# Routing merged with the next image's projection, and one stage for all eight experts

**Profile.** One profiled execution on the slowest core, in us unless ns is written; L12 is line 12 of the kernel. 1 busy time (PEld: TensorE's weight loads), 2 busy tenths in 40 slices (PEclk: granted clock), 3 DMA queues, 4 the chain that ended last, 5 costly groups with the idle time before them and its releaser, 6 DMA issues. The chain is left out here.

```text
span 10146.1 us, 119518 instructions
## 1 busy us (share of the span) xinstructions
PE 7614.2 (75%) x42302; PEld 3675.8 (36%) x42302; DVE 6829.5 (67%) x12758; ACT 4582.0 (45%) x7390; POOL 3071.3 (30%) x2099
## 2 busy tenths in 40 slices
PE   5777778697777967777786977779677777869574
PEld 2352235323353233523353223532345233532353
DVE  5867686685866777676866858667775768668213
ACT  3534554354543635335543545336454355435321
POOL 4610173102810046101631028100551017310342
PEclk9987899788987989878997889879898789977797
DMA  2010000100001000100001000100001000010125
GB/s 87 1 48 1 13 17 1 48 1 20 10 23 26 1 29 1 48 1 15 15 1 48 1 26 1 32 16 1 23 1 48 1 11 10 1 48 1 29 58 181
DMA packets 144438, 239.38 MB, mean 24 GB/s; under 512 B 38340, under 2 KB 109807, under 8 KB 137297
## 3 DMA queue, kind: packets, MB, share of 16 engines
q1 hardware_dynamic: 108752, 198.01, 6.8%
q0 software_dynamic: 16512, 24.07, 0.8%
q10 hardware_dynamic: 18560, 9.44, 0.3%
HBM read 135.42 MB, written 122.68 MB: 25 GB/s over the span
## 5 line engine op out<-in xcount | busy, mean ns | idle before, releaser
L1723 DVE TENSOR_REDUCE l_attention_mx<-bank 128x1 f32<-128x512 f32 (+3 forms) x2880 | 1750.5, 658 | 522.0 <-PE bank L1570 256.4
L1666 ACT ACTIVATE l_attention_pr<-bank 128x1024 f32<-128x1024 f32 (+3 forms) x1856 | 1403.4, 798 | 940.0 <-PE bank L1587 932.4
L715 POOL TENSOR_TENSOR l_scan_hc<-l_scan_state,l_scan_cbc 128x960 f32<-128x960 f32 (+1 forms) x640 | 1357.1, 2137 | 142.6 <-DVE l_scan_state L692 136.6
L1570 PE MATMUL bank<-l_attention_K,l_attention_Q 48*128 48x512 f16 (+3 forms) x3200 | 1101.6, 409 | 77.8 <-DVE l_attention_mx L1723 58.3
L623 PE MATMUL bank<-l_scan_hc,cf 128*128 128x480 f32 (+1 forms) x2560 | 1138.4, 564 | 16.5 <-POOL l_scan_hc L715 16.5
L692 DVE TENSOR_TENSOR_SCAN l_scan_state<-bank,l_scan_end,l_scan_u 128x480 f32<-128x480 f32 (+1 forms) x1024 | 1120.1, 1148 | 7.2 <-ACT bank L660 7.2
L1689 POOL TENSOR_SCALAR_AFFINE_SELECT l_attention_pr<-l_attention_pr 128x256 f32<-128x256 f32 x576 | 232.9, 409 | 2614.9 <-ACT l_attention_pr L1666 2610.5
L1587 PE MATMUL bank<-l_attention_Q,l_attention_K 51*128 51x512 f16 (+3 forms) x3712 | 801.0, 350 | 63.3 <-DMA l_attention_Q<-l_attention_rows 35.7
L1601 PE MATMUL bank<-l_attention_pr,l_attention_V 128*32 128x512 f32 (+3 forms) x7424 | 834.8, 525 | 0.0
L639 ACT ACTIVATE l_scan_cbc<-bank 128x480 f32<-128x480 f32 (+1 forms) x640 | 355.4, 555 | 817.1 <-POOL l_scan_hc L715 622.2
L953 PEld LDWEIGHTS bank<-l_attention_V,l_attention_pr 128*128 128x128 f32 x5184 | 691.0, 194 | 54.6 <-ACT l_attention_pr L991 3.2
(11 more groups left out here) (348 smaller groups left out, 12559.4 us busy)
## 6 DMA issues: line engine op xcount, KB each, us to landing
dram_parts<-l_attention_hl SPq DMA_DIRECT2D x64, 576.0 KB, 10.7
l_attention_Q<-dram_parts SPq DMA_DIRECT2D x48, 576.0 KB, 7.2
l_attention_K<-dram_parts SPq DMA_DIRECT2D x48, 576.0 KB, 7.9
dram_y<-dram_zero SPq DMA_DIRECT2D x16, 1152.0 KB, 8.5
l_combine_y<-dram_y SPq DMA_DIRECT2D x8, 2304.0 KB, 17.9
dram_buf<-A SPq DMA_DIRECT2D x10, 1188.0 KB, 13.9
l_expert_xe<-dram_buf SPq DMA_DIRECT2D x48, 247.5 KB, 3.1
X<-in_x SPq DMA_DIRECT2D x16, 576.0 KB, 8.1
```

What stands on the lines that cost most here:

```text
L715: nc.gpsimd.tensor_tensor(hc[:, s % LAG, :, 0:w], state[:, s % LONG, :, 0:w], mid(cbc[:, s % RING, 0:w], NH2), ALU.mult).then_inc(z.hc_rdy, 1)
L1570: ins = nc.tensor.matmul(bank[:, b, a * n * P:(a + 1) * n * P], Q[at:at + ROWS, r, j * P:(j + 1) * P], K[at:at + ROWS, r, m0 * P:(m0 + n) ...
L1666: nc.scalar.activation(pr[:, at:at + 2, c0:c0 + w], bank[:, 2 * (e % 2):2 * (e % 2) + 2, c0:c0 + w], ACT.Exp).then_inc(z.p_rdy, 1)
L1723: nc.vector.tensor_reduce(mx[:, units[u][0], h0:h0 + 2 * nh - 1:2, j, m0 // GN], bank[:, first_bank((what, x)), 0:nh * n * P].rearrange("p ...
```

**Old kernel.**

| | us |
|---|---|
| median of 3 runs | 10158.1 (10137.52 to 10159.14) |
| profiled execution, its own time | 10147.81 |
| its span in the trace | 10146.1 |
| TensorE matmul busy | 7614.2 (75%) |
| VectorE busy | 6829.5 (67%) |
| ScalarE busy | 4582.0 (45%) |
| GpSimd busy | 3071.3 (30%) |
| first image: routing's first VectorE instruction | starts 1209.12 |
| second image: VectorE's last instruction of the projection | ends 1352.60 |
| second expert pair: its first load is issued | 9678.16 |
| third expert pair: the same | 9798.54 |
| combine: its first load is issued | 10039.57 |

**Task.**

```python
x = x + _L0_conv_ref(_gn(x), ...)          # xz = x @ W_in; xc = conv3x3(xh); xp = xc @ W_xproj
                                           # dt = softplus(...); scan; silu(z); W_out
x = _L1_conv_ref(x, ...)
t = _to_tokens(x)
t = t + _L2_attn_ref(_ln_t(t), ...)
t = t + _L2_ffn_ref(_ln_t(t))
t = t + _L3_attn_ref(_ln_t(t), ...)
t = t + _L3_ffn_ref(_ln_t(t), ...)

def _L3_ffn_ref(x, gate_w, w1, b1, w2, b2):            # E, K, F = 8, 2, 512
    N = Bx * Tx
    C = math.ceil(CAP_FACTOR * N / E)
    xf = x.reshape(N, Dx)
    probs = jax.nn.softmax(xf @ gate_w.T, axis=-1)
    topk_vals, topk_idx = jax.lax.top_k(probs, K)
    topk_vals = topk_vals / topk_vals.sum(-1, keepdims=True)
    flat_e = topk_idx.reshape(N * K)
    onehot = jax.nn.one_hot(flat_e, E, dtype=jnp.int32)
    pos = jnp.cumsum(onehot, axis=0)[jnp.arange(N * K), flat_e] - 1
    keep = pos < C
    pos_safe = jnp.where(keep, pos, C)
    buf = jnp.zeros((E, C + 1, Dx), x.dtype).at[flat_e, pos_safe].set(xf[token_ids])
    h = jax.nn.gelu(jnp.einsum('ecd,edf->ecf', buf[:, :C], w1) + b1[:, None, :], approximate=False)
    expert_out = jnp.einsum('ecf,efd->ecd', h, w2) + b2[:, None, :]
    gathered = expert_out[flat_e, jnp.minimum(pos_safe, C - 1)]
    w = (topk_vals.reshape(N * K) * keep).astype(x.dtype)
    return (gathered * w[:, None]).reshape(N, K, Dx).sum(axis=1)
```

**Patch.** Three things change. The routing of image b and the projection of image b + 1 become one stage (`l3_route_and_project`), with the programs of the two put in turn on each engine, and the row copies run in the same stage as the routing that they follow. The loop over images is written out, and the tiles that outlive the projection share one block of memory (`Arena`) with the tiles of the attentions. Last, the eight experts run in one stage of 48 batches; the two weight buffers are refilled while the other expert works. `project_programs` and `route_programs` hold the code of the old stages in functions, unchanged but for what is shown.

```diff
+class Arena:
+
+    def __init__(self, nc, ctx, words):
+        self.nc, self.words, self.at = nc, words, 0
+        self.memory = tiles(nc, ctx)("work", [P, words])
+
+    def take(self, shape, dt):
+        n, size = 1, 2 if dt in (BF16, F16) else 4
+        for d in shape[1:]:
+            n *= d
+        words = -(-n * size // 64) * 16
+        if self.at + words > self.words:
+            return None
+        ap = self.memory[0:shape[0], self.at:self.at + words]
+        self.at += words
+        ap = (ap if dt == F32 else ap.bitcast(dt))[:, 0:n]
+        names = "abcd"[:len(shape) - 1]
+        return ap if len(shape) == 2 else ap.rearrange("p (" + " ".join(names) + ") -> p " + " ".join(names), **dict(zip(names, shape[1:])))
...
+def project_programs(nc, A, k, m, z, t):
+
+    bank = k.bank
+    RING = 3
...
+                pe.wait_ge(z.xp_sb, q + 1)
+                if counted is not None and q == 0:
+                    pe.wait_ge(counted, 1)
+                if q:
+                    pe.wait_ge(z.relu, q)
+                for h in range(NH2):
+                    ins = nc.tensor.matmul(bank[:, 5 + h, 0:n], k.w_dt[:, h * P:(h + 1) * P], xp[:, q % RING, 0:n],
+                                           start=True, stop=True)
...
-            nc.gpsimd.memset(m.gpad[:], 0.0).then_inc(z.clear, 1)
-            pool.wait_ge(z.clear, 1)
-            nc.gpsimd.memset(hpad[:], 0.0).then_inc(z.clear, 1)
-            pool.wait_ge(z.clear, 2)
-            nc.gpsimd.memset(m.D[:], 0.0).then_inc(z.clear, 1)
-            pool.wait_ge(z.clear, 3)
-            send_rows(nc, pool, A, k, z.sent, z.marked)
+            p.clear(pool)
...
+    def put(sp):
+        def at(n):
+            return A[n][bass.ds(b, 1)].rearrange("a p j c -> p (a j) c")
+        sp.dma_start(at("t"), k.X[:]).then_inc(z.r_saved, 16)
+
+    def gates(sp):
+        sp.wait_ge(z.r_routed, 1)
+        sp.dma_start(A["gate"][bass.ds(b, 1)].rearrange("a p j c -> p (a j) c"), gate[:]).then_inc(z.r_saved, 16)
+        sp.wait_ge(z.r_saved, 32)
+
+    def transposes(pe):
+        transpose_tiles(nc, pe, k, k.A5[:, :, 0:C], z.r_tr_ps, z.r_tr_sb, z.r_a_rdy)
+        for i, (j0, n) in enumerate(GROUPS):
+            pe.wait_ge(z.r_tr_sb, i + 1)
+            for j in range(j0, j0 + n):
+                ins = nc.tensor.matmul(bank[:, 4, j * NE:(j + 1) * NE], aT[:, j * P:(j + 1) * P], k.w_g[:],
+                                       start=True, stop=True)
+        ins.then_inc(z.r_lg_ps, 1)
+
+    def counts(pe):
+        pe.wait_ge(z.r_m_rdy, 1)
+        m = M[:].rearrange("p j e -> p (j e)")
+        nc.tensor.matmul(bank[:, 7, 0:NT * NE], k.cstb("before"), m, start=True, stop=True)
+        nc.tensor.matmul(bank[:, 6, 0:NT * NE], k.cstb("ones"), m, start=True, stop=True).then_inc(z.r_cnt, 1)
...
+    def choose(dve, link):
+        norm_stats(nc, link, k.X, st, mv, z.r_ve)
+        dve.wait_ge(z.r_rstd, 1)
+        norm_refine(nc, link, mv[:, :, 1], tmp[:], rstd[:])
+        norm_apply(nc, k.X, mv, rstd, k.A5[:, :, 0:C], z.r_a_rdy)
...
+        v.tensor_tensor(M[:], O[:, 0], O[:, 1], ALU.add).then_inc(z.r_m_rdy, 1)
+
+    def place(dve, link):
+
+        link(v.tensor_tensor(s1[:], top[:, 0, :], top[:, 1, :], ALU.add))
+        link(v.reciprocal(s1[:], s1[:]))
+        for a in range(2):
+            ins = v.tensor_tensor(gate[:, :, a], top[:, a, :], s1[:], ALU.mult)
+        link(ins)
+
+        dve.wait_ge(z.r_cnt, 1)
+        link(v.tensor_copy(base[:, 0, :], k.carry[:]))
+        for j in range(NT):
+            dst = base[:, j + 1, :] if j + 1 < NT else k.carry[:]
+            link(v.tensor_tensor(dst, base[:, j, :], bank[:, 6, j * NE:(j + 1) * NE], ALU.add))
+        v.tensor_tensor(base[:], base[:], bank[:, 7, 0:NT * NE].rearrange("p (j e) -> p j e", e=NE), ALU.add).then_inc(z.r_based, 1)
+        dve.wait_ge(z.r_based, 1)
+        for a in range(2):
+            link(v.tensor_tensor(et[:], O[:, a], base[:], ALU.mult))
+            link(v.tensor_reduce(ps[:, :, a], et[:], AX.X, ALU.add))
...
+def l3_route_and_project(nc, A, k, b, m):
+
+    with ExitStack() as ctx, stage(nc, PROJECT + " " + ROUTE + " sent marked") as (block, z):
+        p = project_programs(nc, A, k, m, z, tiles(nc, ctx, "l0_project_"))
+        r = route_programs(nc, A, k, b, z, tiles(nc, ctx, "l3_route_"))
+
+        @block.sync
+        def _(sp):
+            r.put(sp)
+            sp.wait_ge(z.r_saved, 16)
+            sp.wait_ge(z.r_a_rdy, len(GROUPS))
+            p.load(sp, b + 1)
+            r.gates(sp)
+
+        @block.tensor
+        def _(pe):
+            r.transposes(pe)
+            p.transposes(pe)
+            r.counts(pe)
+            p.matmuls(pe, counted=z.r_based)
+
+        @block.scalar
+        def _(act):
+            nc.scalar.preload_act_table_set(LN_EXP)
+            r.activations(act)
+            p.copies(act)
+            p.activations(act)
+
+        @block.gpsimd
+        def _(pool):
+            p.clear(pool)
+            pool.wait_ge(z.r_a_rdy, len(GROUPS))
+            pool.wait_ge(z.r_routed, 1)
+            send_rows(nc, pool, A, k, z.sent, z.marked)
+
+        @block.vector
+        def _(dve):
+            link = linker(dve, z.r_link)
+            r.choose(dve, link)
+            p.groups(dve)
+            r.place(dve, link)
+            p.main(dve)
+
+
+def l3_experts(nc, A, k):
 
     bank, cap = k.bank, A["cap"]
     R, S = 120, next(s for s in (4, 3, 2, 1) if cap % (120 * s) == 0)
     NX, NF, W = cap // (R * S), FF // P, R * S
...
-            r = A[n].rearrange("(e q s p) c -> e q p s c", e=NE, s=S, p=R)[bass.ds(2 * e + q // NX, 1)]
-            return r.rearrange("a q p s c -> q p (a s) c")[q % NX]
-
-        def weight(n, i):
-            return A["L3_ffn_" + n][bass.ds(2 * e + i, 1)]
+            return A[n].rearrange("(q s p) c -> q p s c", s=S, p=R)[q]
+
+        def weights(sp, e):
+            i = e % 2
+            if e >= 2:
+                sp.wait_ge(z.o_ps, (e - 1) * NX)
+                sp.wait_ge(z.o_sb, (e - 1) * NX)
+                sp.wait_ge(z.h_sb, (e - 1) * NX * NF)
+            sp.dma_start(w1[:, i], A["L3_ffn_w1"][e]).then_inc(w_in[i], 16)
+            sp.dma_start(b1[:, i], A["L3_ffn_b1"][e].rearrange("(f p) -> p f", p=P)).then_inc(w_in[i], 16)
+            sp.dma_start(w2[:, i], A["L3_ffn_w2"][e].rearrange("(f p) c -> p f c", p=P)).then_inc(w_in[i], 16)
+            sp.dma_start(b2[:, i], A["L3_ffn_b2"][e:e + 1].to_broadcast([R, C])).then_inc(w_in[i], 16)
 
         @block.sync
         def _(sp):
             with nc.allow_non_contiguous_dma(reason="biases"):
                 sp.dma_start(x[:, 0], rows("buf", 0)).then_inc(x_in[0], 16)
-                for i in range(2):
-                    sp.dma_start(w1[:, i], weight("w1", i).rearrange("a c f -> c (a f)")).then_inc(w_in[i], 16)
-                    sp.dma_start(b1[:, i], weight("b1", i).rearrange("a (f p) -> p (a f)", p=P)).then_inc(w_in[i], 16)
-                    sp.dma_start(w2[:, i], weight("w2", i).rearrange("a (f p) c -> p (a f) c", p=P)).then_inc(w_in[i], 16)
-                    sp.dma_start(b2[:, i], weight("b2", i).to_broadcast([R, C])).then_inc(w_in[i], 16)
-            for q in range(1, NB):
-                if q >= 3:
-                    sp.wait_ge(z.tr_ps, q - 2)
-                    sp.wait_ge(z.at_rdy, q - 2)
-                sp.dma_start(x[:, q % 3], rows("buf", q)).then_inc(x_in[q % 3], 16)
+                weights(sp, 0)
+                weights(sp, 1)
+                for q in range(1, NB):
+                    if q >= 3:
+                        sp.wait_ge(z.tr_ps, q - 2)
+                        sp.wait_ge(z.at_rdy, q - 2)
+                    sp.dma_start(x[:, q % 3], rows("buf", q)).then_inc(x_in[q % 3], 16)
+                    if q % NX == 3 and 1 <= q // NX < NE - 1:
+                        weights(sp, q // NX + 1)
...
                 if q % NX == 0:
-                    pe.wait_ge(w_in[q // NX], 64)
+                    pe.wait_ge(w_in[q // NX % 2], 64 * (q // NX // 2 + 1))
...
+def l0_tiles(k):
+
+    m = Kept()
+    k.arena.at = 0
+    m.xc, m.dt, m.zs = (k.arena.take([P, NH2, T], F32) for _ in range(3))
+    m.gpad = k.arena.take([P, SIDE + 2, SIDE + 2], F32)
+    m.D = k.arena.take([SPLIT_ROWS, 2, T], BF16)
+    m.y = m.dt
+    return m
+
+
+def image(nc, A, k, b, m):
+
+    l0_scan(nc, A, k, b, m)
+    l0_finish(nc, k, m)
+    l1_attention(nc, k)
+    l2_attention(nc, A, k)
+    l2_ffn(nc, k)
+    l3_attention(nc, A, k)
+
+
 def program(nc, A, out):
     images = A["x"].shape[0]
     k = Kept()
@@ -2051,25 +2215,16 @@
         k.cleared = ctx.enter_context(nc.semaphore("cleared"))
         scratch(nc, A, images)
         setup(nc, A, k)
-        with nc.Fori(0, images) as b:
-            with ExitStack() as l0:
-                t = tiles(nc, l0)
-                m = Kept()
-                m.xc, m.dt, m.zs = (t(n, [P, NH2, T]) for n in ("xc", "dt", "zs"))
-                m.gpad = t("gpad", [P, SIDE + 2, SIDE + 2])
```

(170 more changed lines are left out.)

307 lines of the change are left out of this document (183 added, 124 removed).

**Outcome.** The kernel now needs 1.5% less time.

The changed kernel takes 10001.6 us (median of 4 runs, 9977.67 to 10011.92) against 10158.62 us: a ratio of 0.9851, 95% interval 0.9834 to 0.9869, so 157 us faster. Its profiled execution is the fastest of the four, 9977.67 us with a span of 9975.9 us.

The account below looks back on a forecast made before the run. No single engine was taken to bound the kernel where the change acts, but a chain at each image boundary. Gains of 127 + 5 + 69 = 201 us gave 9957 us; with a little off for waits, 9965 us, range 9930 to 10015.

Parts of the forecast that it names:

- The hidden load and transposes: Image boundaries: next image's load and transposes hide behind routing, so the convolution starts near 1250.5 instead of 1268.67.
- 127 us for seven boundaries: Image boundaries: the convolution starts 18.2 us earlier at each of seven, with the rest of the projection shifted alike, 127 us.
- 69 us for the experts: Expert stage: refilled weights remove three TensorE gaps between expert pairs, with their slow restart, 23 us each, 69 us.
- 5 us for the last image: After the last image's routing: row copies stay exposed, but one stage fewer gives about 5 us.
- The way to end slower: Row copies' traffic stretches each merged stage by over 30 us, weight refills delay expert batches: about 10,200 us; chance slower 0.02.

**Why the prediction was right, and which of its terms were too large.**

The direction and the time were right: 10001.6 us in a range of 9930 to 10015, forecast 9965. The main cause of the gain is that the next image's load and transposes run behind routing: with that load held back in the otherwise changed kernel, 84 of the 157 us were gone (some 9 of them because routing's gate matmuls met the half clock more often in that kernel, ahead of the held load). The second is the single expert stage, which took 62.9 us less. The sum of the prediction, 201 us, was larger than the 157 us measured, and the range held because it was wide enough for the terms below. The steps, one by one:

**The hidden load and transposes: right, and the main cause.** The prediction said that VectorE would reach the group statistics right after the mask and that the 36.7 us from mask to convolution would become 18.5 us. Averaged over the seven boundaries they went from 37.2 to 17.4 us, 19.9 us less. With the load held until the mask was made, in a stage still merged, they were 29.3 us, so 11.9 us are the hidden load and transposes. Writing the loop out, without merging anything, gained 1.8 us a boundary. The other 6.2 us come with the merged stage: the second half of routing fills VectorE's 4.2 us wait for TensorE before the convolution, which the prediction's sum had in it, and about 2 us of stage end are gone.

**127 us for seven boundaries: too large by 19.6 us.** The whole boundary, from the first routing instruction to the first scan instruction, went from 148.6 to 133.2 us, 15.3 us and not 18.2, or 107.4 us in all. The prediction looked at the stretch that it shortened and took the stretches beside it as fixed. They were not:

- The first half of routing got 3.2 us longer (23.3 to 26.5 us from its start to the mask). GpSimd now clears three tiles at the same time, and a VectorE instruction of 0.18 us took 2.44 us, ending as the clearing ended. With the clearing moved it took 0.18 us again and the boundary 131.3 us. The other 1.0 us is routing's 36 matmuls with the gate weights, which came at the half clock in four of seven boundaries in place of two; in the other kernels that was so in three to seven of seven, with the same code.
- From the end of the convolution to VectorE's last instruction of the projection it got 1.9 us longer (51.9 to 53.8 us). At the first boundary, counted from the mask, TensorE starts on its grid 24.0 us earlier (8.5 us in place of 32.5), but VectorE on its convolution only 19.3 us earlier, so TensorE runs ahead, stands idle, and comes back at half the clock. Here are the timelines of TensorE at the first boundary, before and after, where it waits for VectorE's `l_project_rl`:

```profile
1301.62 3.18 PE L428 MATMUL bank<-l_project_xp,w_dt 96*128 96x480 f32 x4 [3.25 <-DVE l_project_rl L540]
1304.73 2.10 PE L437 MATMUL bank<-dt,w_dtn 128*16 128x480 f32 x4
```

```profile
1280.05 3.54 PE L464 MATMUL bank<-l_project_xp,w_dt 96*128 96x480 f32 x4 [8.01 <-DVE l_project_rl L575]
1283.52 2.83 PE L473 MATMUL bank<-work,w_dtn 128*16 128x480 f32 x4
```

The idle time is 8.01 us in place of 3.25 us, and the two groups take 6.37 us in place of 5.28 us; TensorE's later groups of the projection, and VectorE's last instruction, come 1.1 us later relative to the end of the convolution. It is the same at all seven boundaries: the idle time is 6.5 to 8.0 us in place of 2.3 to 3.3 us. The stretches show the granted clock, 0.50 for 3.4 us before and for 10.2 us after:

```profile
1302.00:1305.40 3.40, 3.40 (x5) 0.81 (x4) 0.66 (x1) 0.57 (x2) 2.48 (x4) 0.50 0.12 40
```

```profile
1275.40:1285.60 10.20, 5.55 (x7) 1.59 (x8) 6.24 (x10) 1.94 (x3) 7.12 (x8) 0.50 0.12 40
```

By the Trainium skill, page "TensorE: Matmul & The Clock Gate", section "What's actually happening", an idle TensorE drops to the lower clock and a busy one rises again. The trace agrees: after, the clock fell to 0.50 at 1275.4, while TensorE stood idle, and rose at 1285.6, with TensorE at work again since 1280.05.

**69 us for the experts: right in kind, 6 us too large.** The expert part went from 482.5 to 419.6 us, 62.9 us, and with the old loop put back into the changed kernel it took 482.5 us. A batch takes 8.33 us in both kernels, so twelve are 100.0 us, and an iteration took 120.6 us: 20.6 us for each of three, 62 us. The prediction counted the idle gap of 21.6 us whole and added 1.4 us for a slow restart. But the gap holds the transposes of two batches, and at the end of an iteration TensorE runs two groups of second products back to back, without the transposes and the 0.9 us wait of a normal batch. A batch as it runs spends 1.5 us on these (9564.11 to 9565.62 in the changed kernel's trace); the gap has to be held against that, not against zero.

**5 us for the last image: 2.8 us.** With the stage of their own gone, the row copies start 0.1 us after the cast of `to` in place of 2.6 us, and that is nearly all of it.

**The way to end slower did not happen.** At the first boundary the row copies took 55.7 us against 54.9 us and ended 29 us before the projection did, and with the weight refills between them the batches stayed at 8.33 us.

**What the prediction did not have: the placement of tiles.** In the two profiled executions 170 us were gained, by the medians 157 us. The shared block of memory, put alone into a kernel with the loop written out, moved it from 10120.84 to 10156.94 us, and part of that is seen in the traces: the second attention takes 2.2 us more of an image there, with TensorE at the half clock for 77 us of it in place of 73 us. In the changed kernel that stage took 186.4 us an image against 183.8 us before. So some 20 us went back in a stage whose code is unchanged but for where its tiles lie. In the profiled execution of the changed kernel, the fastest of its four, other attention stages happened to be shorter by nearly as much, and the eight images took 8255.9 us against 8253.2 us; in the profiled executions of the three kernels that differ from it in one place (the load held, the clearing moved, the old expert loop) they took 8280 to 8298 us. That the medians hold a loss which this one execution escaped fits these figures and is not shown; nor is it shown why a placement moves the clock.

**What to carry to other kernels.**

Price a merged stage from its first to its last instruction. The stretch that gets shorter is easy to read, but the work laid beside it can hold up the engine that sets the end, and an engine set free earlier can idle and lose its clock: here 4 of the 20 us gained between mask and convolution went back so. What an iteration's drained pipeline costs is the iteration's length less the number of batches times the length of one batch in the middle, 120.6 - 12 x 8.33 us here. And a change that needs tiles to move should be measured with the move alone.

**What the runs showed of the hardware.**

- GpSimd's memset holds up some VectorE instructions and not others. A TENSOR_SCALAR of 128x18 took 2.44 us in place of 0.18 us and ended as a memset of 96x4608 bf16 ended, at each merged stage; a TENSOR_TENSOR and a SCALAR_TENSOR_TENSOR of the same size, just before it and under the same memset, took 0.18 us. The Trainium skill, page "SBUF — State Buffer", section "Who interferes with whom", says this: tensor_scalar can use a mode that takes the port shared with GpSimd, and whoever comes second blocks until the first has finished, while an instruction with two inputs in SBUF (the on-chip memory that holds the tiles) is held up only by a GpSimd instruction that reads. A memset only writes, so the trace agrees in both halves.
- The same 36 gate matmuls took 4.6 to 5.3 us or 7.7 us from boundary to boundary of one execution, by whether the clock was at its full level when they came; before, 7.7 us in two of seven boundaries, in the changed kernel in four. That is up to 3 us a boundary with the same code. A slow group of the changed kernel, and a fast one of the kernel before:

```profile
1216.44 7.69 PE L1869 MATMUL bank<-w_g,l_route_aT 128*128 128x8 f32 x36
```

```profile
2400.94 4.57 PE L1812 MATMUL bank<-w_g,l_route_aT 128*128 128x8 f32 x36
```

- With tiles moved and nothing else, the granted clock of a long run of matmuls in the fifth image was 0.95 in place of 1.00, and the same matmuls took 72 us in place of 69 us. Over the eight images the stage took 186.8 us in place of 184.6 us.
